# Graph network on one core: in the two combining passes, rows finished and scattered one tile later and destination rows loaded two tiles further ahead

## The chip, the cores and the metric

One core of a Trainium2 chip runs the kernel. The metric is the device time of one execution in microseconds. Three runs of the kernel before gave a median of 2623.28 us (2620.19 to 2631.12). The profile shown is of one further execution.

## What is computed

Input are 50000 nodes with 256 features each, and 12500 edges sorted by destination. A first layer adds to each node a sum over its incoming edges, and normalizes the row. A second layer is a pair of graph attention convolutions with four heads, whose core is this:

```
def _transformer_conv(x, src, dst, edge_attr, Wq, bq, Wk, bk, Wv, bv, We, be, Ws, bs):
    q = (x @ Wq + bq).reshape(n, H, C)
    k = (x @ Wk + bk).reshape(n, H, C)
    v = (x @ Wv + bv).reshape(n, H, C)
    e = (edge_attr @ We + be).reshape(-1, H, C)
    alpha = jnp.einsum('ehc,ehc->eh', q[dst], k[src] + e) / jnp.sqrt(C)
    ex = jnp.exp(alpha - amax[dst])
    denom = jax.ops.segment_sum(ex, dst, num_segments=n)
    msg = (v[src] + e) * (ex / denom[dst])[..., None]
    out = jax.ops.segment_sum(msg, dst, num_segments=n)
    return out.reshape(n, H * C) + x @ Ws + bs

h = relu(_transformer_conv(x, ...))
out = _transformer_conv(h, ...)
x = _layernorm(x + out)
```

## The kernel before

The edges are cut into TILES = 100 tiles of 128 slots, of which slot 0 carries the running sum of the tile ahead. The kernel has six stages, one after the other: a pass over all nodes that also does the first layer's edges (to about 1110 us), the writing back of the rows that edges touched (to 1250 us), and then, for each of the two convolutions (`l` is 0 and 1), an attending pass over the 100 tiles, a short maximum over each destination's edges, and a **combining pass** over the 100 tiles. The first combining pass runs from 1692 to 1924 us, the second from 2369 to 2601 us.

Nothing schedules the work but the program: each engine has its own list, written as a loop over `o`, in which a helper is called with `o` plus or minus some tiles. The engines meet at semaphores. Tile buffers have EB = 4 slots, so the work on tile t in a slot waits until tile t-4 is done with it. `freed(eng, s, i, o, n, times)` is that wait, `arrived` waits for a load, and `over` for the store that used the slot before. `run(eng, f, total, back, ahead)` calls `f` with `o` from -ahead to total + back - 1.

In a combining pass, with `o` the step of the loop, the engines do this for each tile:

- SyncE (`combine`, line 414): `load_row` (line 361, DMA at L366) loads the tile's 128 destinations, broadcast to 128 partitions, into `e_row`. It waits until the comparison of tile t-4 has read the slot (`eq`). Then L418 loads `e_res`, the residual row of each edge, once tile t-4 is combined (`fin`). Both are called for tile `o`, in this order in the one queue.
- GpSimd (`combine`, line 518): `weigh` of tile o+3 (L512 copies the weights, L513 multiplies the values by them, into `e_rhs`), once the sum of tile o-1 is there (`tot`). Then `scatter` (L459), an indirect DMA that writes the finished rows `e_o` of an earlier tile to `h_table` or `out`: tile o-3 for `l` 0, tile o-5 for `l` 1.
- ScalarE (`combine`, line 673): `carry` of tile o (L590) copies row 0 of the sum of tile o-1 into row 0 of `e_rhs`, then, for `l` 1, `deviation` (L598) of tile o-3. Last, `finish` makes `e_o` from `e_z`: with a relu (L610) on tile o-2 for `l` 0, with the factors of the layer norm (L612) on tile o-4 for `l` 1. `finish` waits for the tile's `fin` or `factor`, and until the scatter that last read the slot of `e_o` has landed.
- TensorE: `sums` (L1040) of tile o, a 128x128 by 128x260 product of `e_eq` with `e_rhs`, after `eq` and `carry` of that tile.
- VectorE (`combine`, line 948): for tile o-1 the denominator (L964, L969) and then four operations (L978) that make `e_z` from the sum and `e_res`. `equal` (L798) of tile o+2 makes `e_eq` from `e_row`, and stands between L969 and L978 for `l` 0, after the statistics (L983) for `l` 1. The last step of tile o-1 raises `fin`.

Of the kernel before, what the change touches and what calls it, by code (L numbers as in the profile page):

```python
# [43 lines left out]
TILES = EB * -(-E // (EB * EPT))  # L44
# [14 lines left out]
def build(nc, a, out):  # L59
    ctx = ExitStack()  # L60
    with ctx:
# [14 lines left out]
        h_table = nc.dram_tensor("h_table", [N, D], F32).ap()  # L76
# [70 lines left out]
        e_z, e_o = e_zo[:, 0], e_zo[:, 1]  # L147
# [87 lines left out]
        def at(i, o, n):  # L235

            return n * i + o, i + o // n, o % n

        def skip(i, o, total):
            return isinstance(i, int) and not 0 <= o < total  # L240
# [24 lines left out]
        def run(eng, f, total, back, ahead, more=0):  # L265

            for o in range(-ahead, total + more + back):
                f(0, o)
# [40 lines left out]
        def all_uses(b, total):  # L309
            return 16 * len(range(b, total, DB))  # L310
# [5 lines left out]
        def _(sp):  # L316
# [44 lines left out]
            def load_row(s, i, o):  # L361
                if skip(i, o, TILES):
                    return
                t, k, b = at(i, o, EB)
                freed(sp, s["eq"], i, o, EB)
                sp.dma_start(e_row[:, b, :], a["dst_rows"][bass.ds(t, 1), :].to_broadcast([P, P])).then_inc(slot["row_in"][b], 16)  # L366
# [40 lines left out]
            for l in range(2):  # L407
                def attend(i, o):
                    load_attr(A[l], a["attr_128"], ED, i, o + 3)
                    spill(A[l], A[l]["res_added" if l else "qs_out"], lambda b: e_qs[:, b, D:2 * D], self_spill[l], i, o)  # L410
                run(sp, attend, TILES, 0, 3)
                all_over(sp, A[l], "spilled")

                def combine(i, o):
                    t, k, b = at(i, o, EB)
                    load_row(CB[l], i, o)
                    freed(sp, CB[l]["fin"], i, o, EB, FIN_STEPS[1 + l])
                    sp.dma_start(e_res[:, b, :], tile_of(self_spill[l], t)).then_inc(slot["self_in"][b], 16)  # L418
                if l == 0:
                    all_over(sp, R0, "scattered")  # L420
                run(sp, combine, TILES, 0, 0)


        @block.gpsimd
        def _(pool):
            nc.gpsimd.memset(ident[:, :], 0.0).then_inc(ident_done, 1)
            pool.wait_ge(ident_done, 1)
            nc.gpsimd.affine_select(out=ident[:, :], in_=ident[:, :], compare_op=ALU.not_equal, fill=1.0,
                                    base=0, pattern=[[-1, P]], channel_multiplier=1).then_inc(ident_done, 1)

            for t in (e_src, e_dst):
                nc.gpsimd.memset(t[:, :, :], 0.0).then_inc(pads_done, 1)
            pool.wait_ge(b0_in, 16)

            def bias(i, o):
                if skip(i, o, GROUPS):
                    return
                g, k, b = at(i, o, DB)
                pool.wait_ge(x_loaded[b], 16 * k + 16)
                v = d_x[:, b, :].rearrange("p (j d) -> p j d", j=J)  # L440
                nc.gpsimd.tensor_tensor(v, v, b0_all[:, None, :].to_broadcast([P, J, D]), ALU.add).then_inc(x_biased, 1)  # L441

            def gather(s, what, buf, table, index, free, i, o):

                if skip(i, o, TILES):
                    return
                t, k, b = at(i, o, EB)
                freed(pool, free[0], i, o, EB, free[1])
                nc.gpsimd.indirect_dma_start(out=buf[:, b, :], out_offset=None, in_=table,  # L449
                                             in_offset=bass.IndirectOffsetOnAxis(ap=index[:, t:t + 1], axis=0),  # L450
                                             bounds_check=N - 1, oob_is_err=False).then_inc(slot[what][b], 16)

            def scatter(s, table, rows, ready, i, o):
                if skip(i, o, TILES):
                    return
                t, k, b = at(i, o, EB)
                over(pool, s, "scattered", k, b)
                ready(t, k, b)
                nc.gpsimd.indirect_dma_start(out=table, out_offset=bass.IndirectOffsetOnAxis(ap=last_idx[:, t:t + 1], axis=0),  # L459
                                             in_=rows[:, b, :], in_offset=None,  # L460
                                             bounds_check=N - 1, oob_is_err=False).then_inc(slot["scattered"][b], 16)

            def bias_dst(i, o):
                if skip(i, o, TILES):
                    return
                t, k, b = at(i, o, EB)
                arrived(pool, G0, "dst_in", k, b)
                nc.gpsimd.tensor_tensor(e_dst[:, b, :], e_dst[:, b, :], b0_all[:, :], ALU.add).then_inc(G0["dst_biased"], 1)

            def first_pass(i, o):  # L470
                if isinstance(i, int) and o == -4:
                    pool.wait_ge(pads_done, 2)
                    pool.wait_ge(index_in, 48)
                    pool.wait_ge(idx_step, 3)
                bias(i, o + 4)
                bias_dst(i, o - 1)
                gather(G0, "src_in", e_src, a["x"], src_idx, (G0["T_psum"], 1), i, o + 3)
                gather(G0, "dst_in", e_dst, a["x"], dst_idx, (G0["fin"], FIN_STEPS[0]), i, o + 1)
            run(pool, first_pass, GROUPS, 1, 4, TILES - GROUPS)


            for b in range(DB):
                for stored in (x1_stored, h_stored, y_stored):
                    pool.wait_ge(stored[b], all_uses(b, GROUPS))
            def redo(i, o):
                rows, what = redo_buffer(o)

                def reloaded(t, k, b):

                    pool.wait_ge(slot[what][b], 8 * i + 16 * (R0["before"][what] + o // (2 * EB) + 1))  # L490
                scatter(R0, x1_table, rows, reloaded, i, o)
            run(pool, redo, TILES, EB, 1)
            all_over(pool, R0, "scattered")
            for l in range(2):
                table, residual = ((x1_table, None), (h_table, x1_table))[l]

                def attend(i, o):
                    gather(A[l], "src_in", e_src, table, src_idx, (A[l]["T_psum"], 1), i, o)
                    gather(A[l], "dst_in", e_dst, table, dst_idx, (A[l]["T_psum"], 1), i, o)
                    if residual is not None:  # L500
                        gather(A[l], "res_in", e_res, residual, dst_idx, (A[l]["res_added"], 1), i, o - 2)
                run(pool, attend, TILES, 2 * l, 1)
                pool.wait_ge(SM[l]["exp"], 1)

                def weigh(i, o):

                    if skip(i, o, TILES):
                        return
                    t, k, b = at(i, o, EB)
                    freed(pool, CB[l]["tot"], i, o, EB)  # L510
                    w = ex[:, bass.ds(t * H, H)]
                    nc.gpsimd.tensor_copy(e_rhs[:, b, D:CW], w)  # L512
                    nc.gpsimd.tensor_tensor(e_rhs[:, b, 0:D].rearrange("p (h c) -> p h c", h=H),  # L513
                                            vals[:, bass.ds(t * D, D)].rearrange("p (h c) -> p h c", h=H),
                                            w.rearrange("p (h o) -> p h o", o=1).to_broadcast([P, H, C]),
                                            ALU.mult).then_inc(CB[l]["weighed"], 1)

                def combine(i, o):
                    weigh(i, o + 3)
                    scatter(CB[l], out if l else h_table, e_o, lambda t, k, b: pool.wait_ge(CB[l]["o"], t + 1), i, o - 3 - 2 * l)  # L520
                run(pool, combine, TILES, 3 + 2 * l, 3)
                all_over(pool, CB[l], "scattered")


# [1 line left out]
        def _(act):  # L526
# [126 lines left out]
            for l in range(2):  # L653
                s, c = A[l], CB[l]
# [19 lines left out]
                def combine(i, o):  # L674
                    if not skip(i, o, TILES):
                        carry(c, c["weighed"], e_rhs, CW, bank[(o - 1) % EB], i, o)
                    if l:
                        deviation(c, FIN_STEPS[2], i, o - 3)
                    finish(c, "scattered", l == 0, i, o - 2 - 2 * l)
                run(act, combine, TILES, 2 + 2 * l, 0)  # L680


        @block.vector
# [517 lines left out]
```

## Time and profile before

| what | value |
|---|---|
| three runs, median | 2623.28 us (2620.19 to 2631.12) |
| the profiled execution, its own time | 2613.63 us |
| its span, first to last instruction | 2611.8 us |
| busy in the span | PE 2151.0, DVE 1870.6, ACT 1473.0, POOL 1481.8 us |
| mean granted TensorE clock | 0.872 of full speed |

The two combining passes take 232 and 232 us of the span. Over a whole kernel of six stages with different limits the busy shares say little of one stage, so the views below are cut to windows.

### The profile page before, as it was taken

How to read it: one execution, taken by the hardware profiler on the slowest of the kernel's cores; microseconds unless marked ns; L12 is line 12 of the kernel's file. 1: busy time of each engine (PE TensorE's matmuls, PEld its weight loads, DVE VectorE, ACT ScalarE, POOL GpSimd, SP SyncE). 2: the span in 40 equal slices, each digit the busy share in tenths (PEclk: the TensorE clock that was granted, in tenths of full speed). 3: DMA queues.
4: the chain of work that ended last, by engine and by line, in shares of the span. 5: the costliest groups of instructions: out<-in, count | busy, mean ns of one | idle time of the engine just before them, and what ended most of it. 6: DMA issues, size and time to landing. Idle time of an engine off the chain costs nothing.

```text
span 2611.8 us, 50948 instructions
## 1 busy us (share of the span) xinstructions
PE 2151.0 (82%) x15078; PEld 1867.0 (71%) x15078; DVE 1870.6 (72%) x6645; ACT 1473.0 (56%) x3485; POOL 1481.8 (57%) x1606
## 2 busy tenths in 40 slices
PE   4999999999999999900799999755569999994553
PEld 3999999999999999800688888622248888882221
DVE  7889889999898889800455555566646666668997
ACT  4888888888888888700244444332224444444554
POOL 5444444444444444267544444277777777755775
PEclk9999999999999999955899999855569999995555
DMA  6777777777777777456333333244444444443443
GB/s 209 228 257 244 258 255 239 250 250 236 256 255 255 254 251 248 166 181 194 108 111 111 111 112 111 65 135 136 136 121 143 146 144 143 145 120 98 140 141 105
DMA packets 281430, 461.39 MB, mean 177 GB/s; under 512 B 42794, under 2 KB 199510, under 8 KB 281156
## 3 DMA queue, kind: packets, MB, share of 16 engines
q1 hardware_dynamic: 233156, 332.95, 38.6%
q0 software_dynamic: 48000, 125.19, 16.6%
q8 instruction: 123, 2.02, 0.3%
q14 instruction: 151, 1.24, 0.2%
HBM read 231.66 MB, written 232.24 MB: 178 GB/s over the span
## 4 chain that ended last, share of the span: by engine, by line
PE 66%; DVE 13%; DMA 9%; issue 8%; POOL 1%; ACT 1%; SPq 1%; DVEq 0%; POOLq 0%; ACTq 0%
PE bank L1120 21%; PE bank L1027 18%; DMA e_row<-in_dst_rows 7%; PE bank L1008 6%; PE bank L1070 4%; DVE e_zo L978 4%; PE bank L1117 4%; PE bank L1102 3%; PE bank L1024 3%; PE bank L1130 3%; PE bank L1040 2%; DVE d_st L745 2%; PE bank L1056 1%; DMA x_table<-e_dst,last_idx 1%; PE bank L1103 1%
## 5 line engine op out<-in xcount | busy, mean ns | idle before, releaser
L441 POOL TENSOR_TENSOR d_x<-d_x,b_all 128x1024 f32<-128x1024 f32 x98 | 234.8, 2396 | 483.5 <-DMA d_x<-in_x 477.2
L1040 PE MATMUL bank<-e_rhs,e_eq 128*128 128x260 f32 (+1 forms) x600 | 303.9, 602 | 213.0 <-DVE e_eq L798 108.7
L777 DVE TENSOR_TENSOR e_inT<-bank,e_inT 128x512 fp32r<-128x512 f32 x300 | 206.6, 689 | 324.3 <-ACT e_inT L579 315.5
L1040 PEld LDWEIGHTS bank<-e_rhs,e_eq 128*128 128x128 f32 x600 | 130.8, 271 | 356.0 <-DVE e_eq L798 185.4
L1120 PE MATMUL bank<-w_kv,e_inT 128*128 128x256 f32 x2400 | 379.1, 294 | 0.0
L1120 PE MATMUL bank<-w_qs,e_inT 128*128 128x512 f32 x1200 | 354.1, 431 | 0.0
L1027 PE MATMUL bank<-w_qs,d_hT 128*128 128x256 f32 x2352 | 341.4, 295 | 0.0
L1027 PE MATMUL bank<-w_qs,d_x1T 128*128 128x256 f32 x2352 | 341.1, 295 | 0.0
L1027 PEld LDWEIGHTS bank<-w_qs,d_x1T 128*128 128x128 f32 x2352 | 309.2, 191 | 11.5
L1120 PEld LDWEIGHTS bank<-w_kv,e_inT 128*128 128x128 f32 x2400 | 311.6, 191 | 2.4
L1027 PEld LDWEIGHTS bank<-w_qs,d_hT 128*128 128x128 f32 x2352 | 310.3, 191 | 1.1
L579 ACT ACTIVATE e_inT<-bank 128x512 fp32r<-128x512 f32 x300 | 180.1, 600 | 151.8 <-PE bank L1103 151.8
L664 ACT ACTIVATE e_zo<-bank 128x512 f32<-128x512 f32 x200 | 119.4, 597 | 257.6 <-PE bank L1120 257.6
L1120 PEld LDWEIGHTS bank<-w_qs,e_inT 128*128 128x128 f32 x1200 | 230.3, 192 | 42.5
L1024 PE MATMUL bank<-bias_mm,ones_bf 128*128 128x256 bf16 x784 | 219.9, 280 | 1.3 <-DVE d_x1T L767 1.2
L668 ACT ACTIVATE e_rhs<-bank 128x256 f32<-128x256 f32 x200 | 76.8, 384 | 243.6 <-PE bank L1120 243.6
L1102 PE MATMUL bank<-ident,e_src 128*128 128x128 f32 x400 | 77.4, 276 | 154.4 <-DMA e_dst<-x_table,dst_idx 143.7
L538 ACT ACTIVATE d_x<-d_x,d_rs 128x256 f32<-128x256 f32 x392 | 203.4, 601 | 0.4 <-DVE d_rs L731 0.4
L538 ACT ACTIVATE d_y<-d_y,d_rs 128x256 f32<-128x256 f32 x392 | 202.9, 596 | 0.3 <-DVE d_rs L731 0.3
L902 DVE TENSOR_TENSOR e_prod<-bank,e_rhs 128x256 f32<-128x256 f32 x200 | 85.0, 425 | 161.8 <-ACT e_rhs L668 161.8
L449 POOL DMA_INDIRECT e_src<-x_table,src_idx x100 | 100.5, 1005 | 175.8 <-PE bank L1103 165.5
L1117 PE MATMUL bank<-bias_mm,ones_bf 128*128 128x256 bf16 (+1 forms) x600 | 189.9, 316 | 3.6 <-DVE e_atT L777 3.2
(136 smaller groups left out, 5234.0 us busy)
## 6 DMA issues: line engine op xcount, KB each, us to landing
d_x<-in_x SPq DMA_DIRECT2D x98, 512.0 KB, 6.3
x_table<-d_x SPq DMA_DIRECT2D x97, 512.0 KB, 4.9
h_table<-d_h SPq DMA_DIRECT2D x97, 512.0 KB, 7.4
out<-d_y SPq DMA_DIRECT2D x97, 512.0 KB, 2.7
self_spill<-e_zo SPq DMA_DIRECT2D x200, 128.0 KB
e_res<-self_spill SPq DMA_DIRECT2D x200, 128.0 KB, 2.2
e_row<-in_dst_rows SPq DMA_DIRECT2D x300, 64.0 KB, 3.2
e_attr<-in_attr SPq DMA_DIRECT2D x100, 128.0 KB
```

What stands on the lines that cost most here:

```text
L441: nc.gpsimd.tensor_tensor(v, v, b0_all[:, None, :].to_broadcast([P, J, D]), ALU.add).then_inc(x_biased, 1)
L538: last = nc.scalar.activation(dst[:, b, j * D:(j + 1) * D], src[:, b, j * D:(j + 1) * D], ACT.Identity, bias=d_rs[:, which, 1, j:j + 1], s ...
L579: nc.scalar.activation(dst[:, b % 2, HI, :], psum, ACT.Copy).then_inc(s["T_hi"], 1)
L664: nc.scalar.activation(e_qs[:, b, :], bank[5 + b % 2][:, :], ACT.Copy).then_inc(s["qs_out"], 1)
L777: last = nc.vector.tensor_tensor(dst[:, b % 2, LO, :], psum, dst[:, b % 2, HI, :].bitcast(F32), ALU.subtract)
L1008: last = nc.tensor.transpose(bank[T_BANK[kk]][:, j * P:(j + 1) * P], src[:, b, j * D + kk * P:j * D + (kk + 1) * P], ident[:, :])
L1024: nc.tensor.matmul(dst, ones_bf[:, :], bias_mm[:, 2 * layer, D:2 * D], start=True, stop=False)
L1027: last = nc.tensor.matmul(dst, srcT[:, b % 2, d, kk * GROUP + j * P:kk * GROUP + (j + 1) * P], w_qs[layer][:, w, kk, D:2 * D], start=False ...
L1040: nc.tensor.matmul(tot[:, 0:width], e_eq[:, b, :], rhs[:, b, 0:width], start=True, stop=True).then_inc(s["tot"], 1)
L1102: nc.tensor.transpose(cols_of(bank[o % 2], kk), cols((e_src, e_dst)[kk // 2], b, kk % 2), ident[:, :])
L1117: nc.tensor.matmul(out_, ones_bf[:, :], bias, start=True, stop=False)
L1120: last = nc.tensor.matmul(out_, part_cols(b, d, first + kk), w[:, p, kk, col:col + width], start=False, stop=(d, p, kk) == (HI, HI, 1))
```

## The change

Three places change, all inside the combining passes, and no instruction is added or dropped.

1. SyncE calls `load_row` for tile o+2, and `e_res` still for tile o. The loop starts two steps sooner. This holds for both passes.
2. ScalarE's `finish` is called for tile o-3-l. For `l` 0 that is o-3, one later than before, and for `l` 1 it is o-4, as before.
3. GpSimd's `scatter` is called for tile o-4-l: for `l` 0 that is o-4, one later than before, and for `l` 1 it is o-5, as before.

```diff
                 def combine(i, o):
+                    load_row(CB[l], i, o + 2)
+                    if skip(i, o, TILES):
+                        return
                     t, k, b = at(i, o, EB)
-                    load_row(CB[l], i, o)
                     freed(sp, CB[l]["fin"], i, o, EB, FIN_STEPS[1 + l])
                     sp.dma_start(e_res[:, b, :], tile_of(self_spill[l], t)).then_inc(slot["self_in"][b], 16)
                 if l == 0:
                     all_over(sp, R0, "scattered")
-                run(sp, combine, TILES, 0, 0)
+                run(sp, combine, TILES, 0, 2)
...
                 def combine(i, o):
                     weigh(i, o + 3)
-                    scatter(CB[l], out if l else h_table, e_o, lambda t, k, b: pool.wait_ge(CB[l]["o"], t + 1), i, o - 3 - 2 * l)
-                run(pool, combine, TILES, 3 + 2 * l, 3)
+                    scatter(CB[l], out if l else h_table, e_o, lambda t, k, b: pool.wait_ge(CB[l]["o"], t + 1), i, o - 4 - l)
+                run(pool, combine, TILES, 4 + l, 3)
...
                         deviation(c, FIN_STEPS[2], i, o - 3)
-                    finish(c, "scattered", l == 0, i, o - 2 - 2 * l)
-                run(act, combine, TILES, 2 + 2 * l, 0)
+                    finish(c, "scattered", l == 0, i, o - 3 - l)
+                run(act, combine, TILES, 3 + l, 0)
```

On SyncE, at the start of the first combining pass, the queue before reads as follows (`c0_eq` and `c0_fin` are the counts of `eq` and `fin` in that pass):

```order
L366 DMA e_row<-in_dst_rows 128x128
L418 DMA e_res<-self_spill0 128x256
L366 DMA e_row<-in_dst_rows 128x128
L418 DMA e_res<-self_spill0 128x256
L366 DMA e_row<-in_dst_rows 128x128
L418 DMA e_res<-self_spill0 128x256
L366 DMA e_row<-in_dst_rows 128x128 [waits c0_eq]
L418 DMA e_res<-self_spill0 128x256 [waits c0_fin]
```

These are tiles 1 to 4. The row of tile 5 comes next, behind the wait for `fin` of tile 0. Now, from the rows of tiles 1 and 2 on:

```order
L366 DMA e_row<-in_dst_rows 128x128 x2
L420 DMA e_res<-self_spill0 128x256
L366 DMA e_row<-in_dst_rows 128x128
L420 DMA e_res<-self_spill0 128x256
L366 DMA e_row<-in_dst_rows 128x128 [waits c0_eq]
L420 DMA e_res<-self_spill0 128x256
L366 DMA e_row<-in_dst_rows 128x128 [waits c0_eq]
L420 DMA e_res<-self_spill0 128x256
L366 DMA e_row<-in_dst_rows 128x128 [waits c0_eq]
L420 DMA e_res<-self_spill0 128x256 [waits c0_fin]
```

The rows of tiles 4, 5 and 6 now stand ahead of the first wait for `fin`, where before only that of tile 4 did. From then on the row of tile t stands behind the `e_res` load of tile t-3, where it stood behind that of tile t-1.

On ScalarE, at the start of the first combining pass, before (`bank0` to `bank3` hold the sums, `e_zo` is `e_z` and `e_o`):

```order
L590 ACTIVATE e_rhs<-zero_row 1x260 [waits c0_weighed]
L590 ACTIVATE e_rhs<-bank0 1x260 [waits c0_tot,c0_weighed]
L590 ACTIVATE e_rhs<-bank1 1x260 [waits c0_tot,c0_weighed]
L610 ACTIVATE e_zo<-e_zo 128x256 [waits scattered0,c0_fin]
L590 ACTIVATE e_rhs<-bank2 1x260 [waits c0_tot,c0_weighed]
L610 ACTIVATE e_zo<-e_zo 128x256 [waits scattered1,c0_fin]
```

And now:

```order
L592 ACTIVATE e_rhs<-zero_row 1x260 [waits c0_weighed]
L592 ACTIVATE e_rhs<-bank0 1x260 [waits c0_tot,c0_weighed]
L592 ACTIVATE e_rhs<-bank1 1x260 [waits c0_tot,c0_weighed]
L592 ACTIVATE e_rhs<-bank2 1x260 [waits c0_tot,c0_weighed]
L612 ACTIVATE e_zo<-e_zo 128x256 [waits scattered0,c0_fin]
L592 ACTIVATE e_rhs<-bank3 1x260 [waits c0_tot,c0_weighed]
```

One more carry stands ahead of the first finish, and so ahead of each finish of this pass. On GpSimd the scatter moves by one pair of L512 and L513 in the same way, so that seven scatters stand at the end of the pass with nothing between them, where six did.

## Rows read from the trace of the kernel before

**Rows 1.** The page, the chain that ended last: shares of the span by engine and line

```profile
PE 66%; DVE 13%; DMA 9%; issue 8%; POOL 1%; ACT 1%; SPq 1%; DVEq 0%; POOLq 0%; ACTq 0%
PE bank L1120 21%; PE bank L1027 18%; DMA e_row<-in_dst_rows 7%; PE bank L1008 6%; PE bank L1070 4%; DVE e_zo L978 4%; PE bank L1117 4%; PE bank L1102 3%; PE bank L1024 3%; PE bank L1130 3%; PE bank L1040 2%; DVE d_st L745 2%; PE bank L1056
```

**Rows 2.** The waits, 1692 to 1924 us: us in total, times, longest us

```profile
ACT e_zo L610 <- DVE e_zo L978: 152.8, 98, 2.5
DVE e_eq L798 <- DMA e_row<-in_dst_rows: 67.5, 85, 1.6
POOL h_table L459 <- issue: 38.7, 89, 0.7
```

**Rows 3.** The chain, first pass: first row load, one lap, last: start us, us, what

```profile
1697.59 3.06 DMA e_row<-in_dst_rows
...
1799.29 0.04 SPq L418
...
1799.37 2.96 DMA e_row<-in_dst_rows
...
1802.35 0.07 DVE e_eq L798
...
1802.55 0.86 DVE e_zo L978 x4
...
1803.54 0.17 DVE e_nrm L964
1803.72 0.04 SPq L418
...
1914.67 3.03 DMA e_row<-in_dst_rows
```

**Rows 4.** The timeline, first pass, GpSimd: start us, us, engine, line, what, idle before

```profile
1697.20 0.19 POOL L512 COPY e_rhs<-ex 128x4 f32<-128x4 f32 x1 [0.88 <-PE bank L1040]
1699.02 0.19 POOL L512 COPY e_rhs<-ex 128x4 f32<-128x4 f32 x1 [1.06 <-PE bank L1040]
1699.93 1.06 POOL L459 DMA_INDIRECT h_table<-e_zo,last_idx  x1 [0.16 <-issue]
1709.84 1.03 POOL L459 DMA_INDIRECT h_table<-e_zo,last_idx  x1 [0.17 <-issue]
...
1801.45 0.61 POOL L513 TENSOR_TENSOR e_rhs<-vals,ex 128x256 f32<-128x256 f32 x1
1802.32 1.03 POOL L459 DMA_INDIRECT h_table<-e_zo,last_idx  x1 [0.26 <-issue]
1804.69 1.03 POOL L459 DMA_INDIRECT h_table<-e_zo,last_idx  x1 [0.57 <-issue]
...
1922.88 0.98 POOL L459 DMA_INDIRECT h_table<-e_zo,last_idx  x1 [0.43 <-issue]
1924.29 0.98 POOL L459 DMA_INDIRECT h_table<-e_zo,last_idx  x1 [0.42 <-issue]
```

**Rows 5.** The timeline, first pass, ScalarE

```profile
1697.23 0.38 ACT L590 ACTIVATE e_rhs<-bank 1x260 f32<-1x260 f32 x1 [1.45 <-PE bank L1040]
1699.05 0.38 ACT L590 ACTIVATE e_rhs<-bank 1x260 f32<-1x260 f32 x1 [1.14 <-PE bank L1040]
...
1801.07 0.42 ACT L610 ACTIVATE e_zo<-e_zo 128x256 f32<-128x256 f32 x1 [1.38 <-DVE e_zo L978]
1803.44 0.42 ACT L610 ACTIVATE e_zo<-e_zo 128x256 f32<-128x256 f32 x1 [1.69 <-DVE e_zo L978]
```

**Rows 6.** GpSimd's scatter and multiply, 1692 to 1925 us, by line: ns min/median/max, landing

```profile
L459 POOL DMA_INDIRECT h_table<-e_zo,last_idx x100: 977/1027/1075, 1699.9 to 1924.3; - x100
DMA to landing us min/median/max: 2.1/2.6/4.1
L513 POOL TENSOR_TENSOR e_rhs<-vals,ex x100: 602/611/662, 1692.9 to 1912.0; 128x256 f32<-128x256 f32 x100
```

**Rows 7.** Rows' load and comparison, 1692 to 1925 us, the same columns

```profile
L798 DVE TENSOR_SCALAR e_eq<-e_row,dst_f x100: 256/286/656, 1692.0 to 1917.7; 128x128 f32<-128x128 int32 x100
DMA to landing us min/median/max: 2.8/3.1/3.7
```

**Rows 8.** The timeline, second pass: first and last of 100 statistics, two at 2450 us

```profile
2374.47 0.43 DVE L983 BATCH_NORM_STATS2 e_st<-e_zo 128x6 f32<-128x256 f32 x1
2449.78 0.43 DVE L983 BATCH_NORM_STATS2 e_st<-e_zo 128x6 f32<-128x256 f32 x1
2451.99 0.43 DVE L983 BATCH_NORM_STATS2 e_st<-e_zo 128x6 f32<-128x256 f32 x1
2596.26 0.43 DVE L983 BATCH_NORM_STATS2 e_st<-e_zo 128x6 f32<-128x256 f32 x1
```

**Rows 9.** The chain, 2369 to 2600 us: longest and shortest of its seven row loads

```profile
2511.17 3.85 DMA e_row<-in_dst_rows
...
2562.66 3.35 DMA e_row<-in_dst_rows
```

**Rows 10.** The timeline, second pass, GpSimd: its longest gap

```profile
2420.48 1.03 POOL L459 DMA_INDIRECT out<-e_zo,last_idx  x1 [2.10 <-ACT e_zo L612]
```

## The prediction

> **What bounds the kernel now.** I read the chain that ended last first. TensorE's projections hold most of it, but one transfer stands out: the load of the destination rows has 7% of the span, some 170 us [rows 1]. Such a load can be asked for at any time, since its data are inputs, so a chain that goes through it is a matter of order. The chain cut to time shows where: 47 pieces of it are such loads between 1697.59 and 1914.67 us, in the first combining pass [rows 3], one every 217.1 / 46 = 4.7 us, and only seven in the second [rows 9].
>
> The chain of one lap in the first pass shows why [rows 3]. SyncE issues the load of `e_res` at 1799.29, and the row load stands behind it in the queue. That load takes 2.96 us. Then come the comparison, four operations of `e_z` and the next tile's denominator on VectorE, and at 1803.72 SyncE issues again. One lap is 1803.72 - 1799.29 = 4.43 us. The row of tile t stands behind the `e_res` load of tile t-1, which waits for `fin` of tile t-5; after it lands, `eq` of tile t and then `fin` of tile t-3 follow in VectorE's order. So a lap spans two tiles. Landings of 2.8 to 3.7 us [rows 7] make it 2.2 to 2.6 us a tile. VectorE waits 85 times for a row, 67.5 us in all, and ScalarE's finish waits 98 times for VectorE [rows 2].
>
> The scatters give the pace of the pass: the first starts at 1699.93 and the last at 1924.29 [rows 4], 224.36 us for 99 intervals, 2.27 us a tile.
>
> The second pass is another case. Statistics follow each other by 2451.99 - 2449.78 = 2.21 us in its steady stretches, where VectorE has no gaps, and by (2596.26 - 2374.47) / 99 = 2.24 us over all [rows 8]. VectorE is the bound there, and the rows are late only now and then.
>
> **The change part by part.**
>
> *Rows two tiles ahead.* The row of tile t now stands behind the `e_res` load of tile t-3, which waits for `fin` of tile t-7, and its own slot is released by `eq` of tile t-4, in the same step of VectorE. The lap of 4.43 us spans four tiles, 1.1 us a tile. It stops being a bound. What is late next?
>
> - The chain of carries. A carry needs the sum of the tile ahead, and a sum needs the carry. While the rows of the first four tiles were there in advance, this loop ran with all other work of a tile beside it, at 1699.05 - 1697.23 = 1.82 us [rows 5].
> - GpSimd. The scatter, copy and multiply of a tile, back to back, took (1709.84 - 1699.93) / 5 = 1.98 us over five intervals [rows 4]. Of that the scatter itself is 1.03 us and the multiply 0.61 us [rows 6].
>
> GpSimd is the longer, so the pass should run at 1.98 us a tile. Now the sum. The weighing of tile 6 starts at 1699.02 as before [rows 4]; that of tile 7 follows a carry lap later, at 1700.84, and the first scatter 1699.93 - 1699.02 = 0.91 us after it, at 1701.75. Up to the weighing of tile 99, 92 scatters follow at 1.98 us: 182.2 us, to 1883.9. Seven scatters are left, at 1924.29 - 1922.88 = 1.41 us each [rows 4]: 9.9 us, to 1893.8. Before, the last one started at 1924.29, so 30.5 us are saved. From this I take 1.9 us. In the second pass GpSimd once stood still for 2.10 us ahead of a scatter [rows 10] where 0.17 us is usual; such a gap costs nothing beside a slower VectorE, but all of itself once GpSimd is the bound. First pass: -28.6 us.
>
> In the second pass the seven late rows go. Their loads took 3.35 to 3.85 us [rows 9]. All that the pass loses against 2.21 us a tile is 221.8 - 99 x 2.21 = 3.0 us [rows 8], and the stumbles at its start are in that too. The gain is between 0 and 3.0 us; I take 1.
>
> *Finish one tile later, first pass.* Two rows must be told apart. ScalarE waits 152.8 us ahead of the finish for VectorE's `e_z` [rows 2], and the next carry is queued behind it, so the finish looks like a bound. But VectorE is late there because of the rows: in the stretch with rows at hand the carries came every 1.82 us with a finish between them [rows 5]. So I cost the later finish at 0 us in the steady stretch. Its cover is GpSimd's 0.16 us a tile over the carry loop; without it, the finish would cost at most that, 15 us over the pass.
>
> *Scatter one tile later.* Same number, same distance behind the finish. It moves one scatter to the end of the pass, where it costs 1.41 us, and takes it from the start, where the step of tile 7 shrinks from 1.98 to 1.82 us. The cost is 1.3 us, and it is in the sum above.
>
> *What SyncE is moved past.* At the start of a pass the rows of tiles 4 and 5 now stand ahead of the `e_res` of tiles 2 and 3, behind a wait for `eq`. The first `e_eq` comes at 1692.0 [rows 7], and the first scatter, which needs tile 0 alone, at 1699.93, so those loads have several microseconds: 0 us.
>
> Sum: -28.6 - 1.0 = -29.6, in round numbers -30 us. On the profiled execution's own 2613.63 us that gives 2583.6 us. That execution lies 9.65 us below the median of the three runs shown; the same 30 us taken from the median give **2593 us**.
>
> The price of the new floor has two ends. GpSimd's steady interval can't be much lower than 1.96 us (1.03 + 0.61 us [rows 6], 0.17 us ahead of the scatter and some 0.15 us of the copy [rows 4]). Towards the slow side, the multiply took from 602 to 662 ns, whatever ran beside it [rows 6], so 1.98 + 0.06 = 2.04 us, or 5.5 us more, is the nearest bound. The comparison of 286 ns [rows 7] may now fall anywhere in GpSimd's round; if the two excluded each other fully, the interval would be 2.27 us. I stay at 1.98 us, since that stretch had all the same work in it. The Trainium skill (GPSIMD Engine Reference, Specifications) says that GpSimd shares its SBUF interfaces with VectorE, with contention when VectorE runs in a 2-port mode or reads two SBUF inputs. By that rule the first rival below gains weight, and the trace has shown only the 60 ns of spread.
>
> **The rivals.**
>
> 1. *GpSimd slows down beside a VectorE that no longer waits.* Between the 0.06 and 0.29 us above lies 0.17 us a tile, 92 times 0.17 = 16 us: the gain shrinks to 14 us, 2609 us. Against it stands the narrow spread of the multiply.
>
> 2. *The gap ahead of the scatter is GpSimd's own.* 89 of the scatters have an idle time of 38.7 us ahead of them that is put down to nothing [rows 2]. If GpSimd needs it, its round is 2.3 us already and nothing moves: 2622 us, with only the second pass's 1 us. Against it: scatters started 0.83 us after the end of their finish (1801.07 + 0.42 to 1802.32, and 1803.44 + 0.42 to 1804.69), once with a gap of 0.26 and once with 0.57 us [rows 4, 5]. The gap follows ScalarE, and where the rows were at hand it was 0.17 us.
>
> 3. *Slower: the scatter's landing closes a loop.* The finish of tile t waits until the scatter of tile t-4 has landed, the next carry is queued behind the finish, then come the sum, the weighing of tile t+8 and behind it the scatter of tile t+1: five tiles. A lap is the landing plus 0.42 (finish), 1.82 (carry and sum), 0.8 (copy and multiply) and 0.17 us. With the median landing of 2.6 us it is 5.8 us, or 1.16 a tile. It decides from 5 x 1.98 - 3.2 = 6.7 us of landing on, and makes the kernel slower than before from 5 x 2.27 - 3.2 = 8.2 us on. The longest of 100 landings was 4.1 us [rows 6]. At a landing of 10 us it would be 2.64 us a tile, 37 us more than before: 2660 us. The Trainium skill (DMA: Bandwidth & Descriptors, Latency and other measured facts) has the access time of HBM rise tenfold under high load, which speaks for this rival; no row here shows such a rise in this pass.
>
> That the rows are not loaded earlier at all can be excluded: the queue's order shows it.
>
> **How the numbers follow.** Forecast, -22 to -36 us: 0.83. Rival 1: 0.07. Rival 2: 0.06. Rival 3: 0.02. The remaining 0.02 is for something I don't see, and I count it as no change. The low end is the largest gain, 30.5 us with no gap, 1.8 us for a round of 1.96 and 3.0 us in the second pass, 35 us, less 6 us for the median itself, since the runs shown spread over 11 us and the profiled one lies lower still: 2582. The high end is the round of 2.04 us (24 us of gain) and 7 us for the median: 2606. Rival 1's centre lies just outside. A measurement of this kernel tells 0.5%, 13 us, from no change. Faster by more than that: the forecast and most of rival 1, 0.90. Within it: 0.08. Slower: 0.02.
>
> **What would show each step.** Right: the row loads are gone from the chain in both passes, and VectorE's waits for them in the first pass fall from 67.5 us to under 3. The scatters of the first pass stand 1.96 to 2.04 us apart, with 0.17 us ahead of each, and the last starts some 29 us sooner after the first weighing. The second pass stays at 2.21 us a tile. Wrong: intervals of about 2.27 us with the gap ahead of the scatter still there (rival 2), a multiply well above 0.61 us (rival 1), or a finish that waits for `h_table` (rival 3). The forecast would also be wrong if the first pass gained the 29 us and another stage gave them back.

## The result and the profile after

The changed kernel takes 2581.09 us in the median of four runs (2578.74 to 2583.65), the kernel before 2621.74 us in four (2613.01 to 2631.12). The ratio is 0.9845, with an interval of 0.9808 to 0.9881: 41 us faster, and between 31 and 50. The forecast was 2593 us, and its range ended at 2582. So the time fell the way that was forecast, and 0.9 us further than the range allowed.

In the page of the changed kernel, the chain that ended last (shares of the span, by engine and by line) has lost the row loads, which had 7% in [rows 1]:

```profile
PE 68%; DVE 12%; issue 9%; POOL 5%; DMA 4%; ACT 1%; SPq 0%; DVEq 0%; POOLq 0%; ACTq 0%
PE bank L1122 22%; PE bank L1029 19%; PE bank L1010 6%; PE bank L1072 4%; PE bank L1104 3%; PE bank L1026 3%; DVE e_zo L980 3%; PE bank L1119 3%; PE bank L1132 3%; POOL h_table L461 2%; POOL e_rhs L515 2%; PE bank L1042 2%; DMA x_table<-e_d
```

GpSimd's scatter and multiply (L461, L515) stand in it instead. Cut to time, the chain holds no row load in either combining pass. The granted clock of TensorE was 0.50 of full speed, the lower of its two levels, in the first pass of both kernels, so the clock has no part in the difference. The timeline of GpSimd in the middle of the first combining pass, start and duration in us, shows its round:

```profile
1784.79 1.03 POOL L461 DMA_INDIRECT h_table<-e_zo,last_idx  x1 [0.16 <-issue]
1785.83 0.20 POOL L514 COPY e_rhs<-ex 128x4 f32<-128x4 f32 x1
1785.98 0.61 POOL L515 TENSOR_TENSOR e_rhs<-vals,ex 128x256 f32<-128x256 f32 x1
1786.76 1.03 POOL L461 DMA_INDIRECT h_table<-e_zo,last_idx  x1 [0.17 <-issue]
1787.80 0.20 POOL L514 COPY e_rhs<-ex 128x4 f32<-128x4 f32 x1
1787.95 0.61 POOL L515 TENSOR_TENSOR e_rhs<-vals,ex 128x256 f32<-128x256 f32 x1
1788.73 1.03 POOL L461 DMA_INDIRECT h_table<-e_zo,last_idx  x1 [0.17 <-issue]
```

The round is 1.97 us, back to back, and the gap ahead of the scatter is 0.16 to 0.17 us here, where [rows 4] had 0.26 and 0.57 us. Only the seven scatters at the end of the pass, with nothing between them, have 0.30 us. The pass's first multiply, its first scatter and its last two answer to [rows 4]:

```profile
1690.44 0.60 POOL L515 TENSOR_TENSOR e_rhs<-vals,ex 128x256 f32<-128x256 f32 x1
...
1699.29 1.09 POOL L461 DMA_INDIRECT h_table<-e_zo,last_idx  x1 [0.15 <-issue]
...
1889.77 0.97 POOL L461 DMA_INDIRECT h_table<-e_zo,last_idx  x1 [0.30 <-issue]
1891.04 0.97 POOL L461 DMA_INDIRECT h_table<-e_zo,last_idx  x1 [0.30 <-issue]
```

From first to last scatter it is 191.75 us, against 224.36 us. The waits of the pass, 1690 to 1893 us (us in total, times, longest), answer to [rows 2]:

```profile
ACT e_zo L612 <- DMA h_table<-e_zo,last_idx: 76.9, 71, 2.3
POOL h_table L461 <- issue: 16.9, 97, 0.3
ACT e_zo L612 <- DVE e_zo L980: 9.1, 6, 2.0
```

No wait for `e_row` is left. The finish no longer waits 98 times for VectorE but 71 times for the landing of an earlier scatter, and the gaps ahead of the scatters fell from 38.7 to 16.9 us. By line, in the same window (ns min/median/max, then the landing in us), answering to [rows 6, 7]:

```profile
L461 POOL DMA_INDIRECT h_table<-e_zo,last_idx x100: 970/1029/1087, 1699.3 to 1891.0; - x100
DMA to landing us min/median/max: 2.1/3.7/4.3
L515 POOL TENSOR_TENSOR e_rhs<-vals,ex x100: 602/613/720, 1690.4 to 1881.3; 128x256 f32<-128x256 f32 x100
```

```profile
L800 DVE TENSOR_SCALAR e_eq<-e_row,dst_f x99: 257/436/781, 1689.8 to 1881.3; 128x128 f32<-128x128 int32 x99
```

In the median the scatter and the multiply take as long as before, but the longest multiply went from 662 to 720 ns. The scatter's landing rose from 2.6 to 3.7 us, the row load's from 3.1 to 3.4 us, and the comparison on VectorE from 286 to 436 ns. None of them holds the pass back, as the unbroken round of GpSimd shows. The second pass, first and last statistics, answering to [rows 8]:

```profile
2341.30 0.43 DVE L985 BATCH_NORM_STATS2 e_st<-e_zo 128x6 f32<-128x256 f32 x1
2562.50 0.43 DVE L985 BATCH_NORM_STATS2 e_st<-e_zo 128x6 f32<-128x256 f32 x1
```

That is 221.2 us against 221.8.

The two profiled spans differ by 33.7 us. From the first multiply of the first pass (1692.91 us before, 1690.44 after) to its last scatter it is 231.4 and 200.6 us, so 30.8 us come from this pass. The second pass gives 0.6 us. Another 2.5 us lie ahead of the first multiply, in code that the change doesn't touch. So on the profiled pair the two passes gave 31.4 us where the sum had 29.6. The medians of the same runs differ by 7 us more than the profiled pair.

### The profile page after: what moved, and what is told of

Read it like the earlier page. It is cut to its first block, busy times and chain, and to the rows that moved or that the text cites. A ratio compares the mean times of both kernels' runs of the same rounds, so it can differ in the third digit from the quotient of the medians.

```text
span 2578.1 us, 50848 instructions
## 1 busy us (share of the span) xinstructions
PE 2150.8 (83%) x14978; PEld 1869.0 (72%) x15078; DVE 1866.7 (72%) x6645; ACT 1478.2 (57%) x3485; POOL 1493.3 (58%) x1606
## 4 chain that ended last, share of the span: by engine, by line
PE 68%; DVE 12%; issue 9%; POOL 5%; DMA 4%; ACT 1%; SPq 0%; DVEq 0%; POOLq 0%; ACTq 0%
PE bank L1122 22%; PE bank L1029 19%; PE bank L1010 6%; PE bank L1072 4%; PE bank L1104 3%; PE bank L1026 3%; DVE e_zo L980 3%; PE bank L1119 3%; PE bank L1132 3%; POOL h_table L461 2%; POOL e_rhs L515 2%; PE bank L1042 2%; DMA x_table<-e_dst,last_idx 2%; DVE d_st L747 1%; PE bank L1058 1%
## 5 line engine op out<-in xcount | busy, mean ns | idle before, releaser
L1104 PEld LDWEIGHTS bank<-ident,e_src 128*128 128x128 f32 x400 | 56.4, 142 | 185.6 <-issue 157.9
```

The source lines that it names most:

```text
L1104: nc.tensor.transpose(cols_of(bank[o % 2], kk), cols((e_src, e_dst)[kk // 2], b, kk % 2), ident[:, :])
```

## The experiments

Theory L was the prediction's own: the lap through the row load paced the first pass, and GpSimd's round takes over. Theory F made the finish the cause, waiting for VectorE with the next carry behind it. The question that the result had added was why the medians show more than the profiled pair. Ratios are to the kernel before, run on the same chip in the same hour.

The table holds, for each profiled execution, the time from the first multiply to the last scatter of the first pass, the mean interval of scatters 5 to 90 in it, and the time from first to last statistics of the second pass.

| kernel | first pass, us | interval, us | second pass, us |
|---|---|---|---|
| before, as profiled | 231.4 | 2.310 | 221.8 |
| before again, 1 | 233.3 | 2.332 | 222.5 |
| before again, 2 | 238.3 | 2.388 | 222.1 |
| before again, 3 | 233.7 | 2.330 | 224.0 |
| changed, as profiled | 200.6 | 1.986 | 221.2 |
| changed again | 199.8 | 1.976 | 221.2 |
| rows alone, two tiles | 198.6 | 1.973 | 221.2 |
| rows alone, one tile | 198.8 | 1.977 | 221.2 |
| finish and scatter alone | 236.1 | 2.339 | 223.3 |
| rows behind e_res | 439.1 | 4.457 | 366.3 |
| changed, copy on ScalarE | 188.2 | 1.851 | 221.3 |
| changed, no copy | 187.3 | 1.843 | 221.2 |
| changed, no row loads | 199.3 | 1.972 | 220.8 |
| rows alone, copy on ScalarE | 186.7 | 1.848 | 221.1 |

**Rows alone.** SyncE's part of the change, with finish and scatter where they were.

```diff
                 def combine(i, o):
+                    load_row(CB[l], i, o + 2)
+                    if skip(i, o, TILES):
+                        return
                     t, k, b = at(i, o, EB)
-                    load_row(CB[l], i, o)
...
-                run(sp, combine, TILES, 0, 0)
+                run(sp, combine, TILES, 0, 2)
```

> Only the row loads go two tiles further ahead; finish and scatter as before. Theory L: all of the gain, scatters 1.98 us apart in the first pass, and about 1 us faster than the full change since one scatter fewer stands at the end: first weighing to last scatter about 199.5 us against 200.75. Theory F (the finish waiting for late rows of VectorE holds back the next carry, and the shift is needed too): the pass keeps part of the loss, over 205 us.

2577.03 us against 2613.66, ratio 0.9866 (0.9847 to 0.9886). The first pass took 198.6 us, where 199.5 was expected. The whole gain of the pass is in this part. Its finish still waited 42 times for VectorE's `e_z`, 48.9 us in all, and 34 times for a landing, 42.9 us, and it cost nothing:

```profile
ACT e_zo L612 <- DVE e_zo L980: 48.9, 42, 1.8
ACT e_zo L612 <- DMA h_table<-e_zo,last_idx: 42.9, 34, 2.0
```

**Finish and scatter alone.** The two other parts, with the rows as before.

```diff
-                    scatter(..., i, o - 3 - 2 * l)
-                run(pool, combine, TILES, 3 + 2 * l, 3)
+                    scatter(..., i, o - 4 - l)
+                run(pool, combine, TILES, 4 + l, 3)
...
-                    finish(c, "scattered", l == 0, i, o - 2 - 2 * l)
-                run(act, combine, TILES, 2 + 2 * l, 0)
+                    finish(c, "scattered", l == 0, i, o - 3 - l)
+                run(act, combine, TILES, 3 + l, 0)
```

> Only finish and scatter move one tile later in the first pass; rows as before. Theory L: the lap through the row load stays 4.4 us for two tiles, so no gain: the first pass again 231 to 233 us, the time within 3 us of before. Theory F: ScalarE's 152.8 us of waiting ahead of the finish was on the path; the pass gets 10 us or more shorter.

2621.58 us against 2613.66, ratio 1.0020 (1.0003 to 1.0037). Alone, this part makes the kernel 5 us slower, with 1 to 10 us in the interval, and the first pass took 236.1 us, inside the 231.4 to 238.3 us of the unchanged kernel. Theory F falls. Theory L's own 231 to 233 us, and its 3 us on the kernel's time, were missed too, on the slow side. The waits of the pass show VectorE as late for its rows as ever, 73.2 us against 67.5:

```profile
ACT e_zo L610 <- DVE e_zo L978: 126.7, 96, 2.4
...
DVE e_eq L798 <- DMA e_row<-in_dst_rows: 73.2, 78, 2.1
...
POOL h_table L459 <- issue: 16.4, 95, 0.4
```

The last line bears on rival 2. The time ahead of the scatters that is put down to nothing fell from 38.7 to 16.4 us, and the pass did not get shorter: GpSimd now waited 35.1 us for TensorE ahead of its copies instead. So GpSimd doesn't need that gap.

**Rows behind e_res.** The opposite of the change: the row load of a tile follows the `e_res` load of the same tile.

```diff
                     t, k, b = at(i, o, EB)
-                    load_row(CB[l], i, o)
                     freed(sp, CB[l]["fin"], i, o, EB, FIN_STEPS[1 + l])
                     sp.dma_start(e_res[:, b, :], ...).then_inc(slot["self_in"][b], 16)
+                    load_row(CB[l], i, o)
```

> Each row load is issued behind the e_res load of its own tile instead of ahead of it. Theory L: the row of tile t then waits for fin of tile t-4, and the lap of 4.43 us spans one tile: first pass 4.4 us a tile, about 96 x 2.15 = 206 us longer, and the second pass, with 0.9 us more of VectorE work in the lap, about 4.9 us a tile, some 255 us longer: about 3080 us in all. A rival by which row loads only cost what VectorE shows as waiting (67.5 us in 100 tiles) would have the first pass grow by one landing at most per tile minus the idle time already there, well under 150 us.

2979.74 us, in one execution. In the first pass the scatters came every 4.457 us, against 4.43 from the lap's arithmetic. (The lap that was read had a landing of 2.96 us, and the median landing in this pass was 2.9, so the two fit. In the kernel before it was 3.1 us, and two tiles took 4.62.) The rival, which allowed under 150 us for this pass, falls: it grew by 208. In the second pass I was wrong: 366.3 us, 3.70 us a tile, not 4.9. The chain of that pass shows the lap (start us, us, what):

```profile
2702.88 3.22 DMA e_row<-in_dst_rows
...
2706.12 0.06 DVE e_eq L798
...
2706.32 0.18 DVE e_mv L824
...
2706.63 0.17 DVE e_nrm L964
...
2706.80 0.04 SPq L417
...
2706.89 2.93 DMA e_row<-in_dst_rows
```

The four operations of `e_z` are not in it. In this pass they stand ahead of the comparison and run while the row is on its way. This lap took 4.0 us, with a landing of 3.22; with the pass's median landing of 2.9 us it is 3.7 us, not 4.4 as in the first pass. In the kernel before it spanned two tiles, 1.85 us a tile, below VectorE's 2.21. That is why this pass had nothing to gain.

**Rows one tile ahead.** As rows alone, with `o + 1` and `run(sp, combine, TILES, 0, 1)`.

> Row loads only one tile further ahead, finish and scatter as before. Theory L: the lap of 4.43 us then spans three tiles, 1.48 us a tile, below GpSimd's 1.98: the whole gain, first pass 198 to 200 us, as with two tiles ahead. If row loads need more than that (landings behind a burst, or the wait for eq in SyncE's queue), the pass stays above 205 us and VectorE shows waits for rows.

2581.72 us against 2623.67, ratio 0.9834 (0.9800 to 0.9869), first pass 198.8 us. One tile is enough: 4.43 us over three tiles is 1.48 us, below the round of 1.98.

**The changed kernel again,** unchanged, on another chip.

> The changed kernel, unchanged, on the same chip and in the same hour as the kernel before. Theory L: first pass 200 to 202 us at 1.98 us a tile, 1 to 3 us slower than with the row loads moved alone, and runs spread over less than 12 us, since no landing stands in the lap any more; about 34 us below the kernel before. Rival: the 40 us between the first medians are right, and the forecast of 30 us misses a term of 10 us.

2578.56 us against 2623.67, ratio 0.9846 (0.9818 to 0.9874), in six runs from 2573.96 to 2589.99 us. The first pass took 199.8 us, as expected. The spread of 16 us is more than the 12 expected. The ratio gives 40 us, but its interval, 33 to 48 us, holds 34 as well.

**The kernel before again,** three more executions. They ask where the larger difference comes from.

> The kernel before, unchanged, to see how much its own first combining pass differs between executions. Theory L (the pass is paced by a lap through the row load, 4.4 us of which some 3.1 us are the load's landing): time from the first weighing to the last scatter is 231.5 us in the profile shown and moves with the median landing, about 5 us for each 0.1 us of landing, so executions spread by several microseconds more than those of the changed kernel (2578.7 to 2583.7). Theory N (the spread of 18 us between runs of before is from other stages or the host): this pass takes 231 to 232 us again at a landing of 3.1 us, and what is longer lies outside it.

> The kernel before once more, another execution. Theory V (before spreads more than the changed kernel since landings stand in its lap): time from first weighing to last scatter between 231 and 240 us, and its difference from 231.4 us agrees with the total's difference once the start of the pass is subtracted. Theory N: the pass takes 231 to 233 us and all spread is in the stages ahead of it.

> The same again: a second execution on the same chip, with the same expectations.

Ratios 1.0008 (0.999 to 1.0026), 1.0000 (0.9982 to 1.0018) and 1.0007 (0.9995 to 1.0019), so their medians don't differ from those of the same kernel beside them, and the three profiled executions took 2611.68, 2635.58 and 2615.66 us. Two things vary between them. One is the pass: 233.3, 238.3 and 233.7 us, and the execution that the prediction was read from had the shortest of all four, 231.4 us. The row loads in the chain of the pass took 3.11, 3.13, 3.22 and 3.16 us in the mean in these four executions (before, then 1 to 3), and by and large the intervals go with them: 2.31, 2.33, 2.39 and 2.33 us. The median landing in the second had gone up too, in the window of its pass:

```profile
DMA to landing us min/median/max: 2.8/3.2/3.6
```

The other is the start. In the second of them the first pass began at 1707.6 us, in the other two at 1688.8 and 1691.1 us, and the delay is there already at the first scatter after the pass over the nodes, 1132.1 us against 1114.0 and 1116.6. That is code the change doesn't touch; the changed kernel's starts were 1690.4 and 1685.2 us. So theory V holds for the pass and theory N for the larger part of the longest run: of its 22 us over the profiled one, 15 are ahead of the pass and 7 in it.

**The copy on ScalarE.** From the changed kernel, to see whether GpSimd's round is the new floor.

```diff
-                    nc.gpsimd.tensor_copy(e_rhs[:, b, D:CW], w)
+                    if l:
+                        nc.gpsimd.tensor_copy(e_rhs[:, b, D:CW], w)
...
+                def copy_weights(i, o):
+                    if skip(i, o, TILES):
+                        return
+                    t, k, b = at(i, o, EB)
+                    freed(act, c["tot"], i, o, EB)
+                    nc.scalar.activation(e_rhs[:, b, D:CW], ex[:, bass.ds(t * H, H)], ACT.Copy).then_inc(c["copied"], 1)
...
                     if not skip(i, o, TILES):
+                        if not l:
+                            act.wait_ge(c["copied"], o + 1)
                         carry(c, c["weighed"], e_rhs, CW, bank[(o - 1) % EB], i, o)
+                    if not l:
+                        copy_weights(i, o + 3)
...
-                run(act, combine, TILES, 3 + l, 0)
+                if not l:
+                    act.wait_ge(SM[l]["exp"], 1)
+                run(act, combine, TILES, 3 + l, 0 if l else 3)
```

> From the changed kernel, in the first pass the copy of the weights (GpSimd, 0.19 us, of which 0.15 us in its round) moves to ScalarE, three tiles ahead and behind the carry. Theory G (GpSimd's round is the floor of the pass at 1.98 us): the round falls to 1.83 us, just above the carry loop's 1.82; first pass about 187 us, the kernel 13 to 14 us faster than the changed one. Rival (the finish waits 71 times for the scatter's landing, so landings and ScalarE are the floor): no gain, or a loss from 0.2 us more on ScalarE.

2573.69 us, ratio 0.9812 (0.9784 to 0.9839), where the changed kernel had 0.9846 beside it. That is 5 us between the medians and 9 by the ratios, where 13 to 14 were expected, and the intervals overlap. The pass itself is clear: 188.2 us, 12 less. GpSimd's timeline:

```profile
1781.55 1.02 POOL L461 DMA_INDIRECT h_table<-e_zo,last_idx  x1 [0.17 <-issue]
1782.60 0.62 POOL L516 TENSOR_TENSOR e_rhs<-vals,ex 128x256 f32<-128x256 f32 x1
1783.38 1.02 POOL L461 DMA_INDIRECT h_table<-e_zo,last_idx  x1 [0.17 <-issue]
```

The round is 1.83 us here, and 1.851 in the mean. So GpSimd was the floor at 1.98.

**No copy at all** in the first pass, so that its denominators are not computed from the weights.

> From the changed kernel, the copy of the weights is left out in the first pass, on any engine, so the denominators of that pass are not computed from the weights (1.0 stands in their place). Theory G: the round of GpSimd falls to 1.83 us, scatters 1.83 us apart, first pass about 187 us. If the floor is elsewhere (landing, carries), the interval stays at 1.98 us.

2565.95 us in one execution, 187.3 us for the pass and 1.843 us a tile. Leaving the work out gives 0.9 us more than moving it, so on ScalarE it is covered nearly in full.

**No row loads.** From the changed kernel, the first pass loads only four tiles' rows and compares all others with them, so its sums are other sums.

> From the changed kernel, the first pass loads only the rows of its first four tiles and compares the others with those, so the sums of that pass are not the reference's. It asks why the scatter's landing rose from 2.6 to 3.7 us and the comparison from 286 to 436 ns. Theory Q (row loads and scatters share the DMA engines, and are no longer in step): the landing falls back to about 2.6 us, while the comparison stays near 436 ns. Theory S (VectorE and GpSimd now run side by side and share SBUF access): both stay as they are, 3.6 and 0.43 us. The pass stays at 1.98 us a tile in both, since GpSimd sets it.

2580.00 us in one execution, and the pass stays at 199.3 us. Its scatter and its comparison:

```profile
DMA to landing us min/median/max: 2.1/2.5/3.2
L803 DVE TENSOR_SCALAR e_eq<-e_row,dst_f x100: 255/256/736, 1692.2 to 1881.1; 128x128 f32<-128x128 int32 x100
```

The landing fell from 3.7 to 2.5 us, as theory Q had it. The comparison fell as well, to 256 ns, which neither theory had. But that doesn't clear GpSimd. Without the row loads the comparisons fell at other points of GpSimd's round, and the nine of them that took over 350 ns each ended a fixed time behind one of its operations, like those of the changed kernel. The last section shows this.

**Rows alone with the copy on ScalarE.** The last two ideas together, from the kernel before.

> From the kernel before: row loads two tiles ahead, the weights' copy on ScalarE in the first pass, finish and scatter where they were. Theory L and G: GpSimd's round 1.84 us, one scatter fewer at the end than with the shift, first pass 186 to 187 us against 188.2; the kernel about 46 us below the kernel before. If the shift is needed once the carry loop (1.82 us) and GpSimd are this close, the pass is longer than 188.2 us.

2570.13 us against 2620.77, ratio 0.9805 (0.9782 to 0.9828), first pass 186.7 us. By the ratio that is 51 us, where 46 were expected. Its ratio is the lowest of all, though its interval overlaps with that of the changed kernel with the copy on ScalarE. It beats the kernel before beyond doubt; against the changed kernel it ran on another chip, and only the pass, 186.7 us against 200.6 and 199.8, tells them apart clearly. The pass is also 1.5 us shorter than with the shift and the same copy, so the later finish and scatter aren't needed here either.

## Where the prediction was right, and which term was mis-sized

- **What bounds the first pass.** Right, and shown: rows alone give all of it, rows moved one place back cost 208 us, and the lap's arithmetic hit 4.43 us within 0.03. Two details of the reading were off. The shortest landing of 2.8 us makes the lap 2.1 us a tile, not 2.2. And the denominator in the lap releases nothing: SyncE's queue waits for `e_z` alone and goes on 0.3 us after its end, during which the chain happens to list the denominator.
- **The next floor.** Right: 1.98 us forecast, 1.98 to 1.99 measured, and the round shrank by 0.13 us when 0.15 us of it was moved. The forecast from first to last scatter, without the allowance, was 1893.8 - 1701.75 = 192.05 us; it took 191.75. Two small errors cancel in it: the round was 0.006 us longer, and the scatters at the end came every 1.28 us, not 1.41.
- **The first pass, -28.6 us.** This is the step that failed: a term of the sum that was mis-sized, twice. It measured 34.0 us. The 1.9 us for a standstill of GpSimd did not come: 30.8 us on the profiled pair. And the difference was formed against one execution whose pass was the shortest of four. Over all four the kernel before takes 234.2 us in the mean and the changed kernel 200.2 in two: 34.0 us. The rows of the trace gave a new duration that holds from run to run, and an old one that was a favourable draw. I then took this difference from a median that lay 10 us higher, and allowed 6 to 7 us for the median but nothing for the pass. The landings of 2.8 to 3.7 us in [rows 7] stood in the lap, and 0.1 us more in each is 5 us over the pass. But they are the spread within one execution, and don't say how far the mean moves from one to the next. This term alone doesn't explain the miss: with 35.4 us for both passes the forecast would have been 2588 us, inside the range. Of the 7 us from there to the 2581 measured, 1.5 are the fourth run of the kernel before, which brought its median down to 2621.74 us. The cause of the rest stays open, below.
- **The second pass, -1 us.** 0.6 us on the profiled pair, and 222.6 against 221.2 us over four and two executions, 1.4.
- **The finish one tile later, 0 us.** Right for the steady stretch: with the rows early, the finish without the shift waits 49 us for VectorE at no cost. **The scatter one tile later, 1.3 us:** the pass took 200.6 and 199.8 us with the shift and 198.6 without it, 1.6 us, and 188.2 against 186.7 us with the copy moved, 1.5 us. So the finish and the scatter, which moved together, only cost time; all of the gain is SyncE's part. Alone, on the old rows, the shift cost the kernel 5 us (1 to 10), of which this explains a part.
- **Rival 1** occurred in a weak form. The multiply took 613 ns in the median. But it took 671 ns in the 26 rounds in which a comparison of VectorE was already running as it began, about 1.5 us over the pass, and the pace stayed at 1.98 to 1.99 us. The Trainium skill (GPSIMD Engine Reference, Specifications) says that GpSimd shares its SBUF interfaces with VectorE, with contention in some of VectorE's modes. The trace agrees that the two exclude each other, and VectorE, which has slack here, pays most of it: up to half a microsecond a comparison. **Rival 2** is refuted by the 0.17 us gaps, and by the shift alone. **Rival 3's** sign, a finish that waits for `h_table`, did appear, 71 times, and didn't mean what the prediction took it for. At a landing of 3.7 us a lap of its loop is 3.7 + 3.2 = 6.9 us over five tiles, 1.4 us a tile, well under 1.98, and with a landing of 2.5 us (no row loads) the pace was the same. The rise of the landing itself I had not forecast. The Trainium skill (DMA: Bandwidth & Descriptors, Latency and other measured facts) has the access time of HBM rise under high load. The load alone doesn't order the landings here: the DMA engines' busy share in the steady stretch was 0.40 with no row loads, 0.46 before, 0.52 after and 0.57 with the copy on ScalarE, and the landings were 2.5, 2.6, 3.7 and 3.2 us.

What stays open: 34.0 + 1.4 = 35.4 us are accounted for by the two passes. The first comparison gave 41 us (31 to 50) and the one on another chip 40 us (33 to 48), rows alone on a third 35 us (30 to 40). The 5 us between may be the chance of the starts, which moved by up to 22 us between executions of unchanged code, or more long landings in executions that weren't profiled. The profiled executions speak for the starts: the four of the kernel before took 42 us more in the mean than the two of the changed kernel, of which 35.4 lie in the two passes and 7 ahead of the first one, more than half of that from one late start. The medians of the other runs are not settled by that.

## What to carry to other kernels

A load of input data in the chain that ended last is a question of the queue: count over how many tiles the lap through it spans, and divide. Moving the load one place further ahead adds a tile to the divisor, and once the lap is below the next engine's round, more distance buys nothing. And a stage that is paced by a landing has no fixed duration (231.4 to 238.3 us here): take several executions of it before the difference is formed, and let the range grow toward a larger gain if one execution was all there was, since the stage that replaces it may vary less (198.6 to 200.6 us in the five runs paced by the full round of GpSimd).

## What was not expected of the hardware

A comparison of VectorE can be held up by GpSimd until GpSimd's operation has ended. The timeline of the changed kernel shows three cases, start and duration in us:

```profile
1783.89 0.27 DVE L800 TENSOR_SCALAR e_eq<-e_row,dst_f 128x128 f32<-128x128 int32 x1
1783.96 0.67 POOL L515 TENSOR_TENSOR e_rhs<-vals,ex 128x256 f32<-128x256 f32 x1
...
1786.76 1.03 POOL L461 DMA_INDIRECT h_table<-e_zo,last_idx  x1 [0.17 <-issue]
1787.38 0.55 DVE L800 TENSOR_SCALAR e_eq<-e_row,dst_f 128x128 f32<-128x128 int32 x1
...
1789.92 0.61 POOL L515 TENSOR_TENSOR e_rhs<-vals,ex 128x256 f32<-128x256 f32 x1
1789.95 0.68 DVE L800 TENSOR_SCALAR e_eq<-e_row,dst_f 128x128 f32<-128x128 int32 x1
```

In the first the comparison began first and took 0.27 us, and the multiply 0.67 instead of 0.61. In the second it began 0.6 us into a scatter and ended 0.14 us behind it. In the third it began with a multiply and ended 0.1 us behind it. This holds throughout. In the changed kernel all 28 comparisons that began 0.4 to 0.9 us into a scatter ended 135 to 147 ns behind that scatter, however long that made them, and all 20 that began in the first 0.35 us of a multiply ended 0.09 to 0.10 us behind that one. All 56 that took over 350 ns ended at one of these two marks, and so did all 75 with the rows alone, where the median was 769 ns. A comparison that began in the first 0.3 us of a scatter was not held: there were 142 of them in all profiled executions together, and none took over 290 ns. The nine long ones without row loads ended at the two marks too; there 81 of 93 comparisons began at other points of the round, and took 256 ns in the median. So what stretched the comparison was its place in GpSimd's round and not the row loads. Before the change the wait for the row had mostly set that place: VectorE began when the row landed, and 286 ns was the median.

The scatter's landing does depend on the row loads, and on when they are issued. In the changed kernel 60 of the first 93 scatters had a row load issued in their last 1.0 us and landed 3.8 us after their start in the median; 29 had it within 1.0 us behind their end, and landed after 2.9 us. In the kernel before it was 10 with 3.8 us and 79 with 2.6. Without row loads it was 2.5 us, at the same 1.97 us a tile. Which resource the two share wasn't told apart.
